# A gated-attention and channel-mix block: new instruction orders in the head, the first two slots, slots 2 to 6 and the end

**Trace summary.** How to read it: one execution, slowest core, us unless ns; L and a number is a source line. 1 busy time by engine, 2 the same in 40 slices (tenths; PEclk the granted TensorE clock), 3 DMA queues, 4 the chain that set the end, 5 groups by cost and what they waited for, 6 DMA issues and landing times.

```text
span 123.1 us, 3014 instructions
## 1 busy us (share of the span) xinstructions
PE 114.3 (93%) x933; PEld 93.3 (76%) x933; DVE 102.5 (83%) x357; ACT 95.8 (78%) x210; POOL 86.3 (70%) x101
## 2 busy tenths in 40 slices
PE   6998969999898999999999999999999999999930
PEld 2555856897696977897888978897889778988930
DVE  0878899999999699969999799969976998688681
ACT  0657967989899688997899779979898887867540
POOL 5566548699997778796969698868954675459140
PEclk9999999999999999999999999999999999999995
DMA  3953521003331311223032303210212003000203
GB/s 118 280 113 127 169 77 38 21 0 87 108 115 35 112 45 48 67 82 110 0 107 87 110 3 107 64 41 11 80 35 83 21 0 107 5 21 18 70 3 88
DMA packets 12546, 8.65 MB, mean 70 GB/s; under 512 B 2193, under 2 KB 10898, under 8 KB 12530
## 3 DMA queue, kind: packets, MB, share of 16 engines
q1 hardware_dynamic: 11008, 7.26, 20.2%
q10 hardware_dynamic: 1522, 1.20, 3.7%
HBM read 5.36 MB, written 2.11 MB: 61 GB/s over the span
## 4 chain that ended last, share of the span: by engine, by line
PE 69%; DVE 15%; issue 5%; DMA 4%; POOL 2%; ACT 1%; SPq 1%; DVEq 0%; POOLq 0%
PE ps L1104 11%; PE ps L1068 9%; PE ps L1091 4%; PE ps L1037 4%; PE ps L1047 4%; PE ps L931 4%; PE ps L975 4%; PE ps L1004 3%; PE ps L1029 3%; PE ps L971 3%; PE ps L978 3%; PE ps L976 3%; PE ps L1059 3%; DVE st L449 3%; DMA Q<-ratio_rows 3%
## 5 line engine op out<-in xcount | busy, mean ns | idle before, releaser
L307 POOL TENSOR_TENSOR rstd<-var,mhalf 128x8 f32<-128x8 f32 x7 | 14.5, 2070 | 5.6 <-DVE var L478 5.6
L1104 PE MATMUL ps<-wo,gated 128*128 128x128 f32 x128 | 16.2, 279 | 0.5 <-DVE gated L572 0.5
L1068 PEld LDWEIGHTS ps<-a,v 128*128 128x128 f32 x128 | 15.5, 192 | 0.8 <-issue 0.2
L1104 PEld LDWEIGHTS ps<-wo,gated 128*128 128x128 f32 x128 | 14.9, 191 | 1.2 <-issue 0.7
L1068 PE MATMUL ps<-a,v 128*128 128x128 f32 x128 | 15.7, 276 | 0.0
L572 DVE TENSOR_TENSOR gated<-ps,g 128x256 f32<-128x256 f32 x32 | 11.3, 416 | 2.8 <-PE ps L1081 2.7
L781 ACT ACTIVATE v<-ps 128x512 f32<-128x512 f32 x16 | 9.3, 592 | 5.2 <-PE ps L1016 4.5
L364 POOL TENSOR_TENSOR xb<-X,row 128x512 f32<-128x512 f32 x8 | 10.2, 1273 | 2.6 <-DVE xr L538 2.6
L385 POOL TENSOR_TENSOR rstd<-var,mhalf 128x4 f32<-128x4 f32 x7 | 7.1, 1019 | 6.8 <-DVE var L593 6.8
L378 POOL TENSOR_TENSOR rest<-ffn,xb 128x512 f32<-128x512 f32 x7 | 9.0, 1279 | 3.8 <-DVE ffn L580 3.1
L355 POOL TENSOR_TENSOR lqs<-qb,lqs 32x512 fp32r<-32x512 f32 x8 | 10.1, 1264 | 2.1 <-DVE xr L538 1.5
(11 more groups left out here) (110 smaller groups left out, 320.2 us busy)
## 6 DMA issues: line engine op xcount, KB each, us to landing
X<-in_x SPq DMA_DIRECT2D x7, 256.0 KB, 3.9
Q<-ratio_rows SPq DMA_DIRECT2D x7, 256.0 KB, 3.1
out_y<-Y SPq DMA_DIRECT2D x7, 256.0 KB, 2.2
lqs<-lqs ACTq DMA_DIRECT2D x8, 64.0 KB, 2.1
ratio_rows<-qT SPq DMA_DIRECT2D x28, 0.5 KB
kvs<-kvs SPq DMA_DIRECT2D x7, 64.0 KB, 2.0
w<-in_weights SPq DMA_DIRECT2D x1, 320.0 KB, 9.5
w<-in_weights SPq DMA_DIRECT2D x1, 288.0 KB, 3.0
```

Source lines behind the costliest of these rows:

```text
L307: pool.tensor_tensor(rstd[n % 2][:], var[n % 2][:], mhalf[:], ALU.pow).then_inc(rstd_ready, 1)
L1068: pe.matmul(p_att[:, c, tile(t)], v[:, t, c * P:(c + 1) * P], a2[:, t, :], start=(t == 0), stop=False, skip_group_check=True)
L1104: last = pe.matmul(banks[h][:, tile(t)], gated[:, c, tile(t)], wo[:, c, :], start=False, stop=(c == EC - 1), skip_group_check=True)
```

**Starting point.**

| | before |
|---|---|
| median of 3 | 125.59 us (125.08 to 125.67) |
| the profiled execution's own time | 124.87 us |
| its span, first to last instruction | 123.1 us |
| busy, share of the span: TensorE, VectorE, ScalarE, GpSimd | 93%, 83%, 78%, 70% |
| mean granted TensorE clock | 0.99 of full speed |
| chain of waits that ended last: TensorE, VectorE | 69%, 15% of the span |

**Computes.**

```python
xn = layernorm(x)                                   # no weights
# attention branch: D=128, QK=32, H=256, groups of G=64 tokens
h    = ln(xn, ln1_w, ln1_b)
qk   = silu(h @ Wqk.T + bqk);  v = silu(h @ Wv.T + bv)
quad_q, lin_q, quad_k, lin_k = (rope(qk * gamma[i] + beta[i]) for i in range(4))
attn = relu(quad_q @ quad_k.T / G + bias)**2        # inside each group of 64 tokens
lin_kv = lin_k.T @ v / n                            # per sequence, 32 x 256
gate = silu(h @ Wg.T + bg)
att  = ln((gate * (attn @ v + lin_q @ lin_kv)) @ Wo.T + bo, ln2_w, ln2_b)
# feed-forward branch; x_prev is xn shifted by one token
xr = mu_r * xn + (1 - mu_r) * x_prev;  xk = mu_k * xn + (1 - mu_k) * x_prev
ffn = sigmoid(xr @ W_r.T) * (relu(xk @ W_k.T)**2 @ W_v.T)
out = x + att + ffn
```

**Patch.** The arithmetic stays. Four places get another order or another bank.

- Head: the four tiles of the plainly normalized x, which feed the feed-forward branch, are made on ScalarE instead of VectorE, and their transposes come ahead of the rotary heads and go to another bank. One matmul that only kept TensorE busy is gone. VectorE makes unit 1's normalized tiles in two halves around the first mix.
- Slots 0 and 1: own orders on every engine. In slot 0 the transposes of unit 1 go behind the receptance, and the quadratic products ahead of unit 1's projections. The scaled copies `wf` and `bo` are made on GpSimd instead of ScalarE.
- Slots 2 to 6: on TensorE scores come directly behind keys-by-values instead of at the slot's start, gate ahead of qk, linear ahead of rotary, and the transposes of unit u+2 ahead of the output. ScalarE, VectorE and GpSimd are reordered to suit (GpSimd's and VectorE's loops are left out below).
- End: the last output goes to four banks, one for each tile, each with its own signal, instead of two halves; half of the last residual sum moves from VectorE to GpSimd, and the last powers are taken for two, one and one tiles.

```diff
-        p_last = [p_o, p_k]
+
+        p_last = [ps[:, b, 0:D] for b in (3, 4, 6, 2)]
...
+            pool.wait_ge(minus0_ready, 1)
+            pool.tensor_tensor(shift0[:], minus0[:], rstd[0][:, 0, :], ALU.mult).then_inc(shift0_ready, 1)
...
                               rope[0:2 * QK, :].unsqueeze(1).to_broadcast([2 * QK, NB, SEQ]),
                               ALU.mult).then_inc(Z_ready, 1)
-            normalize_mixed()
-            normalize(1)
+            transposed_mixed()
+            normalize(1, range(0, HT))
             flip_ratios(1)
-            transposed_mixed()
-            linear_keys(0, (0, 1, 2))
+            linear_keys(0, range(0, 2))
             mix(0)
-
-            for u in range(units):
-                if u == 0:
-                    low_part(1)
-                    linear_keys(0, (3,))
-                    output_means()
-                    rescale(1)
-                    stats(2)
-                    low_kv(0)
-                    variances(2)
+            normalize(1, range(HT, NT))
+            linear_keys(0, range(2, P // BLOCK))
+
+            output_means()
+            low_part(1)
+            low_kv(0)
+            rescale(1)
+            stats(2)
+            variances(2)
+            gate(0)
+            feed_forward(0)
+            mix(1)
+            flip_ratios(2)
+            linear_keys(1)
...
+            def normalize_mixed(tiles):
+                act.wait_ge(shift0_ready, 1)
+                for t in tiles:
+                    act.activation(xn0[:, t, :], X[0][:, t, :], ACT.Identity, bias=shift0[:, t:t + 1],
+                                   scale=rstd[0][:, 0, t:t + 1]).then_inc(xn_ready, 1)
...
+            def last_output_bias(u):
+
+                act.wait_ge(g_ready, EC * (u + 1))
+                act.wait_ge(kr_ready, u + 1)
+                act.activation(ps[:, 3:5, 0:D], bo[:].unsqueeze(1).to_broadcast([P, HT, D]), ACT.Identity
+                               ).then_inc(obias_ready, 1)
+                act.wait_ge(y_ready, NT * u)
+                act.activation(p_last[HT], bo[:], ACT.Identity).then_inc(obias_ready, 1)
+                act.wait_ge(kv_ready, NB * EC * (u + 1))
+                act.activation(p_last[HT + 1], bo[:], ACT.Identity).then_inc(obias_ready, 1)
...
+            normalize_mixed(range(0, HT))
             act.wait_ge(pbias_ready, 1)
             silu_qk(0)
-            silu_gate(0)
+            normalize_mixed(range(HT, NT))
+            act.wait_ge(row_ready, 1)
+            value_biases(0, 0)
+            value_biases(0, 1)
+            silu_gate(0, 0)
             move_heads(0)
+            silu_gate(0, 1)
             high_queries(0)
 
-            for u in range(units):
-                silu_values(u)
-                if u == 0:
-                    copy_queries(0)
-                scores_relu(u)
-                if u + 1 < units:
+            silu_values(0)
+            copy_queries(0)
+            scores_relu(0)
+            scores_square(0)
+            high_part(1)
+            high_kv(0)
+            keys_relu(0)
+            sigmoid(0)
+            silu_qk(1)
+            centre_output()
+            silu_gate(1, 0)
+            silu_gate(1, 1)
+            output_bias(0)
+            value_biases(1, 0)
+            value_biases(1, 1)
+            move_heads(1)
+            high_queries(1)
+            copy_queries(1)
+            normalize(2)
+
+            for u in range(1, units):
+                if u in (1, final):
+                    silu_values(u)
+                    scores_relu(u)
+                    if u == 1:
+                        high_part(2)
+                    scores_square(u)
+                    keys_relu(u)
+                    high_kv(u)
+                    if u == 1:
+                        silu_qk(2)
+                        silu_gate(2, 0)
+                        silu_gate(2, 1)
+                else:
+                    silu_values(u, (0,))
                     high_part(u + 1)
-                scores_square(u)
-                keys_relu(u)
-                if u:
+                    silu_values(u, (1,))
+                    keys_relu(u)
                     high_kv(u)
-                if u + 1 < units:
+                    scores_relu(u)
+                    scores_square(u)
+                    silu_gate(u + 1, 0)
                     silu_qk(u + 1)
-                if u == 0:
-                    high_kv(0)
-                if u + 1 < units:
-                    silu_gate(u + 1)
+                    silu_gate(u + 1, 1)
                 sigmoid(u)
-                if u == 0:
-                    centre_output()
-                output_bias(u, [p_o] if u < final else p_last)
-                if u and u + 2 < units:
+                if u < final:
+                    output_bias(u)
+                else:
+                    last_output_bias(u)
+                if u + 2 < units:
                     normalize(u + 2)
                 if u + 1 < units:
                     move_heads(u + 1)
-                    value_biases(u + 1)
+                    for h in range(2):
+                        value_biases(u + 1, h)
                     high_queries(u + 1)
                     copy_queries(u + 1)
...
             def project_gate(n):
-                if n:
-                    if n > 1:
+
+                if n:
+                    pe.wait_ge(kr_ready, n)
+                pe.wait_ge(xhi_ready, n + 1)
+                for i, c in enumerate(gate_order(n)):
+                    if n > 1 and i == 1:
                         pe.wait_ge(xnT_ready, n + 1)
-                    pe.wait_ge(kr_ready, n)
-                for c in range(EC):
                     project(n, p_g[:, c, :], W_G + c * P).then_inc(g_done, 1)
...
 
-            def project_output(u, banks):
-                pe.wait_ge(wo_ready, EC + 1)
-                share = NT // len(banks)
+            def project_output(u):
+                pe.wait_ge(wo_ready, EC)
                 for t in range(NT):
-                    h = t // share
-                    if t % share == 0:
-                        pe.wait_ge(obias_ready, u + h + 1)
+                    dst = p_o[:, tile(t)] if u < final else p_last[t]
+                    if u < final:
+                        pe.wait_ge(obias_ready, u + 1)
+                    else:
+                        pe.wait_ge(obias_ready, u + max(t, 1))
                     if t % HT == 0:
                         pe.wait_ge(gated_ready, EC * (NB * u + t // HT + 1))
                     for c in range(EC):
-                        last = pe.matmul(banks[h][:, tile(t)], gated[:, c, tile(t)], wo[:, c, :],
+                        last = pe.matmul(dst, gated[:, c, tile(t)], wo[:, c, :],
                                          start=False, stop=(c == EC - 1), skip_group_check=True)
-                    if t % share == share - 1:
+                    if u == final or t == NT - 1:
                         last.then_inc(o_done, 1)
 
...
-            keep_warm(1, (6,))
             pe.wait_ge(w_split, 2)
             project_qk(0)
             project_gate(0)
+            transposes_mixed()
             rotary_heads(0)
-            transposes_mixed()
             project_values(0)
 
-            for u in range(units):
-                scores(u)
-                if u + 1 < units:
-                    transposes(u + 1)
-                mix_keys(u)
-                receptance(u)
-                if u:
+
+            scores(0)
+            mix_keys(0)
+            receptance(0)
+            transposes(1)
+            keys_by_values(0)
+            quadratic(0)
+            project_qk(1)
+            project_gate(1)
+            mix_values(0)
+            linear(0)
+            mark_output()
+            rotary_heads(1)
+            project_output(0)
+            project_values(1)
+
+            for u in range(1, units):
+                if u in (1, final):
+                    scores(u)
+                    mix_keys(u)
+                    if u == 1:
+                        transposes(2)
+                    receptance(u)
                     keys_by_values(u)
-                if u + 1 < units:
+                    if u == 1:
+                        project_qk(2)
+                    quadratic(u)
+                    if u == 1:
+                        project_gate(2)
+                        rotary_heads(2)
+                    linear(u)
+                    mix_values(u)
+                    project_output(u)
+                    if u == 1:
+                        transposes(3)
+                        project_values(2)
+                else:
+
+                    mix_keys(u)
+                    receptance(u)
+                    keys_by_values(u)
+                    scores(u)
+                    project_gate(u + 1)
                     project_qk(u + 1)
-                if u == 0:
-                    keys_by_values(0)
-                if u + 1 < units:
-                    project_gate(u + 1)
```

(198 more changed lines are left out.)

84 lines of the change are left out of this document (39 added, 45 removed).

**Estimate beforehand.** The prediction took VectorE to bound slots 0 and 1 and TensorE the middle. Gains of 1.9 + 0.6 + 0.5 = 3.0 us from 125.59 gave 122.6 us, range 120.3 to 125.6, faster with 0.78.

**Outcome.** The edit cost 1.5% of the run time.

The changed kernel takes 127.34 us (median of 126.69 to 127.98) against 125.59: ratio 1.0148, 95% interval 1.0079 to 1.0218. It is slower, by 0.8 to 2.2%. Its profiled execution took 126.69 us, with a span of 124.7 us.

A forecast was written before the change was run, and what follows sets the result against it.

The forecast's parts named there:

- Head, slots 0 and 1: Start and first two slots: earlier first mix (about a microsecond) and new orders closing most other waits, 1.9 of 2.79 us gained.
- Slots 2 to 6: Middle slots: no product removed, new order saves only changes between kinds of product, 0.1 us per slot, 0.5 us in all.
- The prediction's own way to a loss: Slots 2 to 6: TensorE waits 0.8 us per slot for ScalarE's squares or normalized tiles, about 126.6 us; slower given 0.13.
- The end: Last output product to last normalized tile, 2.43 us: a bank and signal per tile would save about 0.6 us.

**Why the prediction was wrong.**

**The main cause.** The kernel became slower by 1.75 us, where 3.0 us of gain were forecast. Counted from the first projection the profiles show 1.44 us, and two things of about equal size stand behind it. The first: in slot 0 (the stretch of unit 0) VectorE stood still behind GpSimd. Three short VectorE operations that combine one tensor in SBUF with values per partition (a normalized tile, a variance, the negated means) started while GpSimd was at a sum or product, and ended only when that did: 2.62 us lost on the engine that bounds this slot (busy for 13.86 of the 14.80 us from 14.10 to 28.90, stalls included), against 1.04 us in the kernel before. With three GpSimd operations moved away from them, and nothing else, the changed kernel took 126.07 us, 1.0052 times the kernel before (1.0014 to 1.0089), instead of 1.0148 times (1.0079 to 1.0218). By the medians of the ratios that is 1.2 us. The two intervals overlap a little at their ends, but the profiles say the same: slot 0 fell from 14.81 to 13.88 us and slot 1 from 15.34 to 15.06, 1.21 us. Of slot 0's 0.93 us, 0.47 are TensorE's wait for keys that stood behind a stretched tile; another 0.33 are a shorter wait for the rotary product, which the moves also let start earlier, and what of this is due to blocking and what to GpSimd's new order was not separated. The second thing is the new order of slots 2 to 6, which lost 1.20 us without any stretched operation (below).

The Trainium skill says in "SBUF — State Buffer", section "SBUF: two separate sides", that VectorE and GpSimd share one pair of SBUF ports as "an exclusive lock, not a bandwidth split", for VectorE operations in a two-port mode or with two inputs in SBUF. The trace agrees for GpSimd's sums and products of 512 columns: the tile, the variance and the negated means ended 0.08, 0.03 and 0.02 us after the GpSimd operation beside them. In which mode these three ran the trace does not show.

**Head, slots 0 and 1: the step that failed.** The forecast counted 1.9 us of gain from moving the plain normalization to ScalarE and from the new orders. Its first half was right and even too small: counted from the first projection, the mixed keys of unit 0 start 16.45 - 8.24 = 8.21 us before and 14.94 - 8.40 = 6.54 us after, 1.67 us earlier where about 1 was expected. The second half, that the orders "should close most of the other waits", was assumed and not worked out: what VectorE and GpSimd would do at the same time in the new orders was not looked at. TensorE waited 0.47 us for the transposed keys that VectorE made behind the stretched tiles and 0.48 us for a rotary product behind GpSimd's residual sum, and the next units' statistics came late. Slots 0 and 1 lost 0.08 and 0.40 us. Even with the blocking removed they gained 0.73 us together, so the blocking is not all that was missing from the 1.9.

**A wait taken away comes back elsewhere.** Moving slot 1's gating ahead of the transpose it stood behind removed the wait it was aimed at, and the kernel still took 127.40 us; putting the rotary product ahead of the residual sum gave 127.59 us. The first brought another VectorE operation beside a GpSimd sum, 1.01 us lost. In the second the stalls passed to other operations: 0.65 and 1.09 us, where there had been 0.58 and 1.09. What mattered was which operations overlap, not which of two comes first.

**Slots 2 to 6: the price outweighed the gain.** The forecast put 0.1 us of gain per slot for the new order of products, 0.5 us in all. That size was right: the shortest stretches of a new slot's pieces, from start to start in slots 3 to 6, add up to 13.07 us, where an old slot takes 13.2. But waits came, though not those named as the risk (for ScalarE's squares or for normalized tiles): TensorE waits for the rescaled tiles, 0.48 us in slot 2 and about 0.1 in slot 4, and about 0.15 us for the rotary product in slots 3, 5 and 6, since ScalarE makes its input behind squares and a gate. In sum slots 2 to 6 lost 1.20 us. By their stretches they lost the same 1.20 us without the new head: alone in the kernel before they gave 126.45 us, ratio 1.0058 (1.0030 to 1.0087), but there with a stretched operation (0.88 us for 0.17) ahead of a wait in slot 3. The old slots 2 to 6 behind the new first slots were worse, 128.0 us: with 2.2 us for the one part and 0.7 for the other, the two add up to more than the 1.75 of both. The old order waits 0.97 us in slot 2 for keys that VectorE makes late behind the new first slots; the new order waits 0.48 us there. What else makes the difference was not tried. The prediction's own way to a loss, 0.8 us per slot of waits in slots 2 to 6, ended at 126.6 us; that this is not far from the measured 127.34 is luck, as these slots lost about a quarter of a microsecond each.

**The end: mis-sized.** 0.6 us was counted for a bank and a signal per tile. From the last product to the last normalized tile it takes 2.48 us instead of 2.43, and to the end of the span 0.13 us less. The half residual sum given to GpSimd (0.97 us) stretched VectorE's variance beside it to 0.53 us, where the same form took 0.17 in the kernel before, and three powers in line took 1.75 us. No run changed the end alone.

**What stays open.** With the blocking removed about 0.5% is left by the medians. Counted from the first projection its profile shows only 0.21 us more than the kernel before (115.07 against 114.86): slots 2 to 6 still lose 1.23 us, slots 0 and 1 gain 0.73, the rest 0.29. With unit 3's statistics also made earlier it is 114.76 us, 0.10 less than before, at the same ratio of 1.0052. So part of what is left seems to lie ahead of the first projection, which started at 9.13 and 8.54 us in these two profiles and at 8.24 in that of the kernel before. Whether the new head starts later, or the starts merely vary, is open, and no run took away the waits of slots 2 to 6.

**What to carry to other kernels.**

When operations are moved between or along VectorE and GpSimd, look at which will run at the same time: a VectorE operation of 0.16 us can take over a microsecond beside a GpSimd sum or product. It costs only where somebody waits: in the kernel before two mixes in slots 5 and 6 took 1.44 and 1.55 us instead of 0.74, and TensorE waited for neither. Compare an operation's length with the shortest of its form in the same trace before blaming the order of work. And where an engine is busy nearly throughout a slot, a new order has no room to use: take work or stalls from that engine first.

**What the runs showed of the hardware.**

GpSimd's powers did not block VectorE, long as they are. All engines of the changed kernel in slot 1:

```profile
34.93 1.02 POOL L392 TENSOR_TENSOR rstd<-var,mhalf 128x4 f32<-128x4 f32 x1
...
34.98 0.17 DVE L522 TENSOR_SCALAR var<-mv 128x4 f32<-128x4 f32 x1
...
35.06 0.16 DVE L524 TENSOR_SCALAR var<-mv 128x4 f32<-128x4 f32 x1
35.13 0.16 DVE L529 TENSOR_SCALAR minus<-mv 128x4 f32<-128x4 f32 x1
```

Inside that power none of the three is stretched; beside sums and products the first and the last form took 0.75 and 1.25 us. The section of "SBUF — State Buffer" in the Trainium skill named above has the pair held for the whole GpSimd instruction; for the powers of this trace that does not hold, and the measurement decides. Nor did every VectorE operation stand still beside a sum. The gating, which reads one input from PSUM and one from SBUF, took 1.40 us beside a GpSimd subtraction at 24.5 us, as elsewhere, and the four aggregations of the statistics took 0.38 us inside the residual sum at 22.2 us, as elsewhere. The mixes of the kernel before at 88.95 and 102.02 us, which read two tensors from SBUF, were stretched beside rotary products.

Equal code at the start need not take equal time. The 13 warm-up products are the same in all kernels. They took 4.59 us in the profile of the kernel before, 4.98 in that of the changed one and 5.73 in two of its variants with the same head. The view gives the granted clock as 1.00 there, but in the two longest all products of 512 columns start 0.43 us apart (1.2 columns per ns, the lower of the clock's two levels), while the last five in the kernel before start 0.22 us apart. The first projection started at 8.24, 8.40, 9.24 and 9.22 us in these four. Slots are therefore compared from that projection on.
